# Three fields of one tile fetched row by row by SyncE, and a rewritten end part, in a DLRM tower

## The edit

For tile 14 (the second to last), three fields of 125,000 rows (29, 30, 31) are no longer gathered: SyncE reads each id into a register and starts a transfer of one row of 64 bytes, 384 in all, 33 ahead of its loop and 27 in each of 13 tiles. GpSimd skips these, and the three fields move to the first places of the second group. SyncE's order of loads changes. For the last tile the third chunk of pairs is summed by TensorE, not reduced by VectorE; VectorE's last pieces are summed in two reductions instead of four; TensorE's first steps after the loop change places, and so do two copies in ScalarE's window.

```diff
-LARGE = [f for f in range(F) if f not in SMALL]
+FETCHED = [29, 30, 31]
+FETCHED_TILE = TILES - 2
+LARGE = [f for f in range(F) if f not in SMALL + FETCHED]
+LARGE[7:7] = FETCHED
...
-TURN_SUMS = 2
+TURN_SUMS = 3
...
+FETCHES = [11] + [9] * (FETCHED_TILE - 1)
...
+            def fetch(k):
+                first = sum(FETCHES[:k])
+                for b in range(first, first + FETCHES[k]):
+                    _, rows = nc.values_load_multi_w_load_instructions(
+                        idx[b:b + 1, FETCHED_TILE, FETCHED[0]:FETCHED[0] + len(FETCHED)],
+                        engines=[mybir.EngineType.SP], min_val=0, max_val=VOCABS[FETCHED[0]] - 1,
+                        skip_runtime_bounds_check_because="an id is a row number of its table")
+                    for i, (f, row_of) in enumerate(zip(FETCHED, rows)):
+                        at = (PLACES[1] + i) * D
+                        sp.dma_start(emb[b:b + 1, FETCHED_TILE, at:at + D], tables[f][bass.ds(row_of, 1), :]
+                                     ).then_inc(fetched[i], 16)
+            sp.wait_ge(ids_loaded, 16)
+            sp.wait_ge(distance_made, stretches_done(1, len(STRETCHES) - 1))
+            load_gids(3)
+            fetch(0)
             for t in range(2, TILES):
-                if t + 1 < TILES:
-                    sp.wait_ge(distance_made, stretches_done(t - 1, len(STRETCHES) - 1))
-                    load_gids(t + 1)
                 sp.wait_ge(summed, chunks_done(t - 2, CHUNKS - 1))
                 load_dense(t)
+                if t + 2 < TILES:
+                    sp.wait_ge(distance_made, stretches_done(t, len(STRETCHES) - 1))
+                    load_gids(t + 2)
+                if t <= FETCHED_TILE:
+                    fetch(t - 1)
...
+                        if t == FETCHED_TILE and f in FETCHED:
+                            continue
...
-                dve.wait_ge(landed[1][place], lands * 16 * GROUPS[1])
+                if fetch:
+                    dve.wait_ge(landed[1][place], 16 * (lands * GROUPS[1] - len(FETCHED)))
+                    for field in fetched:
+                        dve.wait_ge(field, 16 * P)
+                else:
+                    dve.wait_ge(landed[1][place], lands * 16 * GROUPS[1])
...
-                piece(0).then_inc(last_made, 1)
-                dve.wait_ge(last_made, 1)
-                sum_pairs(t, place, SUM_AT, PAIR_AT[3] + 3 * row1)
+                piece(0)
                 piece(1).then_inc(made, 1)
-                dve.wait_ge(made, steps_done(t, GROUP1_STEP))
-                sum_pairs(t, place, PAIR_AT[3] + 3 * row1, 3 * P)
                 dve.wait_ge(e_copied, copies_done(t, 2))
                 circle(t, 1)
-                piece(2)
-                piece(3).then_inc(last_made, 1)
-                dve.wait_ge(last_made, 2)
-                sum_pairs(t, place, 3 * P, PAIR_AT[5] + 2 * row2)
+                piece(2).then_inc(last_made, 1)
+                dve.wait_ge(last_made, 1)
+                sum_pairs(t, place, SUM_AT, PAIR_AT[5] + row2)
+                piece(3)
                 piece(4)
                 last_group_inside(t).then_inc(last_made, 1)
-                dve.wait_ge(last_made, 3)
-                sum_pairs(t, place, PAIR_AT[5] + 2 * row2, N_PAIRS)
+                dve.wait_ge(last_made, 2)
+                sum_pairs(t, place, PAIR_AT[5] + row2, N_PAIRS)
...
             t = LAST_TILE
+            sum_chunk(t - 1, 0, 2, GROUP1_STEP)
             layer2(t - 2)
             layer3(t - 2)
-            sum_chunk(t - 1, 0, 2, GROUP1_STEP)
             turn_sums(t - 1, 0, TILES // 2)
...
             pe.wait_ge(z_copied, t + 1)
-            pe.wait_ge(z_summed, sums_done(t, 1))
-            turn(1, 2)
             add_chunks((0, 1))
+            sum_chunk(t, 1, 2, GROUP1_STEP)
             layer3(t - 1)
             pe.wait_ge(z_copied, t + 2)
             add_chunks((2,))
-            pe.wait_ge(z_summed, sums_done(t, 3))
+            pe.wait_ge(z_summed, sums_done(t, 1))
...
+                if before > 1:
+                    copy_y(t - 2)
                 if look:
                     copy_small(t + 1)
-                if before > 1:
-                    copy_y(t - 2)
```

More of the change, by code:

```diff
@@ L208, in dlrm_tower @@
         landed = [[sem(f"landed{g}_{i}") for i in range(2)] for g in range(len(GROUPS))]
+        fetched = [sem(f"fetched{i}") for i in range(len(FETCHED))]
         last_landed = [sem(f"last_landed{i}") for i in range(len(LAST_PIECES))]
@@ L461, in small_products @@
                 if after:
-                    dve.wait_ge(summed, chunks_done(t - 1, TURN_SUMS - 1))
+                    dve.wait_ge(summed, chunks_done(t - 1, 1))
                 nc.vector.tensor_tensor(
@@ L502, in sum_pairs, with window @@
                                         AX.X, ALU.add).then_inc(z_summed, 1)
-            def window(t, place, lands, before=1, look=True, last=False):
+            def window(t, place, lands, before=1, look=True, fetch=False, last=False):
                 small_products(t, before > 0)
@@ L515, in window @@
                 if before > 0:
-                    dve.wait_ge(summed, chunks_done(t - 1, 2))
+                    dve.wait_ge(summed, chunks_done(t - 1, TURN_SUMS - 1))
                     dve.wait_ge(z_summed, sums_done(t - 1, 1))
@@ L532, in window @@
                     dve.wait_ge(summed, chunks_done(t - 2, CHUNKS - 1))
-                sum_pairs(t, place, 3 * P, PAIR_AT[5])
+                sum_pairs(t, place, SUM_AT, PAIR_AT[5])
                 dve.wait_ge(landed[2][place], lands * 16 * GROUPS[2])
@@ L545, in piece @@
                     return group_with_before(t, g, first, n)
-                row1, row2 = GROUP_AT[1], GROUP_AT[2]
+                row2 = GROUP_AT[2]
                 dve.wait_ge(summed, chunks_done(t - 2, CHUNKS - 1))
-                piece(0).then_inc(last_made, 1)
-                dve.wait_ge(last_made, 1)
-                sum_pairs(t, place, SUM_AT, PAIR_AT[3] + 3 * row1)
+                piece(0)
                 piece(1).then_inc(made, 1)
-                dve.wait_ge(made, steps_done(t, GROUP1_STEP))
-                sum_pairs(t, place, PAIR_AT[3] + 3 * row1, 3 * P)
                 dve.wait_ge(e_copied, copies_done(t, 2))
                 circle(t, 1)
-                piece(2)
-                piece(3).then_inc(last_made, 1)
-                dve.wait_ge(last_made, 2)
-                sum_pairs(t, place, 3 * P, PAIR_AT[5] + 2 * row2)
+                piece(2).then_inc(last_made, 1)
+                dve.wait_ge(last_made, 1)
+                sum_pairs(t, place, SUM_AT, PAIR_AT[5] + row2)
+                piece(3)
                 piece(4)
                 last_group_inside(t).then_inc(last_made, 1)
-                dve.wait_ge(last_made, 3)
-                sum_pairs(t, place, PAIR_AT[5] + 2 * row2, N_PAIRS)
+                dve.wait_ge(last_made, 2)
+                sum_pairs(t, place, PAIR_AT[5] + row2, N_PAIRS)
             rest_after_first(0)
@@ L580, in _ @@
                 window(2 * j + 3, 1, j + 2, before=2)
-            window(TILES - 2, 0, TILES // 2, before=2)
+            window(TILES - 2, 0, TILES // 2, before=2, fetch=True)
             window(LAST_TILE, 1, TILES // 2, before=2, look=False, last=True)
```

## What the kernel has to compute

```python
e = jnp.stack([tbl_0[ids[:, 0]], tbl_1[ids[:, 1]], ..., tbl_31[ids[:, 31]]], axis=1)
z = jnp.sum(e[:, row, :] * e[:, col, :], axis=2)     # 496 pairs i < j
h = jnp.concatenate([z, dense_ctx], axis=1)
h = jnp.maximum(h @ W_top1 + b_top1, 0.0)            # 512 x 512
h = jnp.maximum(h @ W_top2 + b_top2, 0.0)            # 512 x 256
y = h @ W_top3                                       # 256 x 1
```

## Where the time went without the edit

| | |
|---|---|
| median of three runs | 597.8 us (597.46 to 598.89) |
| the profiled execution's own time | 597.52 us |
| its span | 595.7 us |
| TensorE matmuls busy | 278.3 us (47%) |
| VectorE busy | 251.0 us (42%) |
| GpSimd busy | 236.5 us (40%) |
| ScalarE busy | 146.4 us (25%) |
| mean granted clock of TensorE | 0.977 of 2.4 GHz |

### Its profile

The page is one execution under the profiler, slowest core; times in us unless marked ns, Lnnn a source line. Parts: engine busy times, 40 slices in busy tenths (PEclk is TensorE's granted clock), DMA queues, the critical chain, the costliest instruction groups (busy, mean ns, idle before and its releaser), DMA issues.

```text
span 595.7 us, 7362 instructions
## 1 busy us (share of the span) xinstructions
PE 278.3 (47%) x2721; PEld 260.9 (44%) x2721; DVE 251.0 (42%) x312; ACT 146.4 (25%) x311; POOL 236.5 (40%) x250
## 2 busy tenths in 40 slices
PE   0200001100000100000030389999999999999988
PEld 0200001100000000000020289999999999999977
DVE  7300000000000200000010298988988889888976
ACT  4600000000000000200000055555455544555222
POOL 6777777777777777777770000000000000000000
PEclk9999999999999999999995599999999999999999
DMA  6600000000000000000000011111100011100000
GB/s 174 209 7 7 7 7 7 7 7 7 8 7 7 8 7 6 6 6 6 6 6 1 0 40 40 39 40 38 38 16 23 38 38 38 38 38 1 1 1 2
DMA packets 19036, 14.51 MB, mean 24 GB/s; under 512 B 9727, under 2 KB 16461, under 8 KB 19022
## 3 DMA queue, kind: packets, MB, share of 16 engines
q1 hardware_dynamic: 10284, 11.69, 6.1%
q0 software_dynamic: 7680, 1.98, 3.4%
q10 hardware_dynamic: 1058, 0.66, 0.4%
HBM read 14.24 MB, written 0.08 MB: 24 GB/s over the span
## 4 chain that ended last, share of the span: by engine, by line
another core or an unknown queue 46%; PE 41%; issue 6%; DVE 3%; ACT 3%; ACTq 1%; DVEq 0%
PE bank L638 14%; PE bank L658 9%; PE bank L620 8%; PE bank L667 5%; PE bank L617 3%; PE bank L674 1%; DVE emb L453 1%; DVE prod L472 1%; ACT bank L795 1%; PE bank L749 1%; ACT parts L799 1%; DVE prod L463 0%; ACTq L283 0%; PE bank L645 0%
## 5 line engine op out<-in xcount | busy, mean ns | idle before, releaser
L359 POOL DMA_INDIRECT emb<-tbl,idx x240 | 235.3, 981 | 75.5 <-issue 74.5
L453 DVE TENSOR_REDUCE emb<-bank 128x480 f32 (+5 forms) x96 | 54.9, 588 | 320.2 <-remote 274.8
L617 PE MATMUL bank<-far_ten,named_ten 100*128 100x160 bf16 x160 | 39.1, 245 | 175.7 <-DVE emb L453 118.1
L620 PE MATMUL bank<-parts,onehot 125*128 125x160 bf16 (+1 forms) x816 | 86.9, 238 | 32.4 <-issue 32.4
L638 PE MATMUL bank<-ident,prod 128*128 128x128 f32 x752 | 96.8, 283 | 1.1 <-ACT named_eight L804 1.1
L617 PEld LDWEIGHTS bank<-far_ten,named_ten 100*128 (+1 forms) x160 | 16.1, 100 | 182.4 <-issue 149.8
L472 DVE TENSOR_TENSOR prod<-emb,bank 128x1904 f32<-128x1904 f32 (+5 forms) x51 | 94.2, 1848 | 0.0
L638 PEld LDWEIGHTS bank<-ident,prod 128*128 128x128 f32 x752 | 90.7, 196 | 1.5 <-ACT named_eight L804 1.3
L620 PEld LDWEIGHTS bank<-parts,onehot 125*128 125x128 bf16 x816 | 66.9, 102 | 37.9 <-issue 37.4
L658 PE MATMUL bank<-zT,w_sb 128*128 128x128 f32 x480 | 63.6, 276 | 1.4 <-ACT zT L852 1.4
L658 PEld LDWEIGHTS bank<-zT,w_sb 128*128 128x128 f32 x480 | 58.2, 192 | 1.8 <-ACT zT L852 1.8
(11 more groups left out here) (69 smaller groups left out, 135.1 us busy)
## 6 DMA issues: line engine op xcount, KB each, us to landing
gids<-small_ids_f SPq DMA_DIRECT2D x16, 544.0 KB
emb<-tbl,idx POOLq DMA_INDIRECT x240
w_sb<-w SPq DMA_DIRECT2D x1, 1024.0 KB
w_sb<-w SPq DMA_DIRECT2D x1, 512.0 KB
tab<-tbl SPq DMA_DIRECT2D x7, 56.0 KB
tab<-tbl SPq DMA_DIRECT2D x5, 70.0 KB
tab<-tbl ACTq DMA_DIRECT2D x5, 70.0 KB
z_last<-dense SPq DMA_DIRECT2D x16, 8.0 KB
```

Source lines behind the costliest of these rows:

```text
L359: nc.gpsimd.indirect_dma_start(emb[:, t, at:at + D], None, tables[f], bass.IndirectOffsetOnAxis(ap=idx[:, t, f:f + 1], axis=0)).then_inc(d ...
L453: nc.vector.tensor_reduce(emb_at(t, SMALL_PLACE + first, n).rearrange("p a x -> p (a x)"), bank[:, LOOK_BANK + r % 2, 0:width_of(r)].rearr ...
L617: nc.tensor.matmul(look, named[0:rows, bass.ts(t, P)], far[0:rows, field * w:(field + 1) * w], start=True, stop=False)
L620: mm = nc.tensor.matmul(look, onehot[:, place, i, :], parts[:, k, CAND_AT[i] * D:CAND_AT[i + 1] * D], start=False, stop=(k == PARTS - 1))
```

## Measured

New time over old: 1.098, so slower.

The changed kernel takes 657.15 us (median of 8 runs, 655.78 to 657.72) against 598.02 us for the kernel before: a ratio of 1.098, 95% interval [1.0968, 1.0995], 59 us slower.

A forecast was written before the change was run, and what follows sets the result against it. The prediction took GpSimd's gathers to bound the kernel up to 339 us and TensorE, at 16.09 us a tile, from there. Sum: 597.8 - 4.2 (gathers) + 0.8 (end) = 594.4 us, range 591.0 to 603.0.

The forecast's parts named there:

- SyncE's budget: SyncE, each tile: 27 transfers take 10.0 us of 16.09 us, leaving some 5 us for register loads and addresses; tight.
- The slack of a tile: SyncE's loop: about one tile of slack, since the ids are loaded a window ahead.
- The slower path it named: SyncE over 13 tiles: 0.75 us an id, 20.3 us a tile, about 632 us; chance of any slower outcome 0.28.
- The gathers: GpSimd's first stretch: three gathers fewer at 1.40 us end it 4.2 us sooner, and TensorE's stretch begins that much sooner.
- The end part: TensorE at the end: added third-chunk sum (2.05 us), earlier sum moved into a 0.92 us gap, 0.3 us for copies; net +0.8 us.

## Looking back

### Why the prediction was wrong

The main cause: SyncE needs 2.24 us for a row of three fetched fields, 20.2 us for the nine rows of a tile and 21.3 us with its loads, while TensorE needs 16.09 us a tile. It became the slowest engine of the steady stretch, for 13 tiles. With the same transfers at row numbers fixed in the program, so without id reads and addresses, the kernel took 594.54 us instead of 657.15 us; with all 240 gathers back and no row transfers 598.63 us.

**SyncE's budget: the step that failed.** The prediction saw that 27 ids a tile have to fit into 16.09 us, priced an issue at 0.37 us, and found some 5 us left for 27 reads and their arithmetic, 0.2 us an id. It called that tight, and then entered nothing for it. What the runs show: a transfer alone takes less than was priced, 0.30 us; but with its read and address an id takes 2.24 / 3 = 0.75 us, so reads and arithmetic take 0.45 us an id, more than twice what was left. 27 x 0.45 = 12.2 us a tile was the mis-sized term, against the 5 us of room. By the rows of the kernel after, 8.5 us of it are the nine reads (9 x 0.94) and the rest the addresses. The 0.2 us an id was only what was left over, divided by 27: the kernel before reads no id into a register, so none of its rows had a duration for that. With reads and addresses gone the kernel took 594.54 us, against the 594.4 us of a sum that had put them at nothing.

A read of one id took 0.50 us (with one field fetched instead of three) and a read of three 0.94 us. From these two sizes one can estimate 0.22 us for each further register and some 0.28 us for the read itself. The Trainium skill's page "Runtime: NRT & Kernel Launch", section "Instruction fetch mechanics", puts a load of a register at "~200 ns/register". The slope here is close to it, but by that figure alone the two reads would take 0.2 and 0.6 us, an estimate; they measured 0.50 and 0.94 us, and the measurement decides.

**The slack of a tile.** The prediction counted the early load of the ids as one tile of slack. Little of it showed: between SyncE's dense loads of tile 2 and tile 15 lay 69.0 us more than before, the overrun of all 13 tiles, and only 6.4 us came back after that, as the stretch from there to the end took 32.1 us instead of 38.5 us. Nor would earlier loads have saved it, as the last of the 384 transfers must land before VectorE can multiply tile 14. With the loads taken off SyncE and issued by GpSimd, the tiles ran 16.1 us apart and VectorE still waited 53.14 us for the fetched rows; the kernel took 646.05 us.

**The slower path it named** was this one: 0.75 us for each id, 20.3 us a tile, about 632 us. Its price for an id was the measured one, though no row stood behind it. The 632 us came out 25 us low because the tile's two loads, with the gaps between them, add about 1.1 us a tile (13 x 1.1 = 14 us), and because a tile of slack (16 us) was taken off; the 6.4 us at the end go the other way, which makes 24 of the 25 us. It was given as the exception, with a chance of 0.28 for all slower outcomes and the range ending at 603 us, and that choice was the error.

**The gathers: the size held.** 3 x 1.40 us was forecast; the pick of VectorE that ends the first stretch came at 335.32 instead of 339.47 us, 4.15 us sooner. Of this 3.5 us reached the first steady tile. With one field fetched, one gather fewer, that pick came at 337.77 us, 1.70 us sooner, and the kernel took 597.02 us. But 1.40 us is an average up to that pick, and the spacing of the issues only in part of the stretch: from 100 to 180 us they stood 1.25 us apart, before as after.

**The end part: not contradicted.** +0.8 us was forecast; with the row transfers alone undone and all gathers back the kernel took 598.63 us, 1.0006 [0.9997, 1.0016] of before, so -0.2 to +1.0 us, which does not tell it from zero. In that run's trace the chunk sum does fill the gap of 0.92 us ahead of layer 2, and from the start of the layer 1 matmuls ahead of that gap to TensorE's last matmul it takes 26.6 us instead of 26.2 us.

**Contention** was not forecast, and in the steady stretch it is not there: the transfers at fixed row numbers left TensorE's tiles at 16.09 us, and transfers with id reads, with the loads issued by GpSimd, left them at 16.1 us. The Trainium skill's page "SBUF — State Buffer", section "SBUF: two separate sides", says "Engine ports and AXI ports are **disjoint**", so that transfers and compute don't slow each other; the tiles of both runs agree.

### What to carry to other kernels

When work moves to an idle engine, add up that engine's instructions per tile, each with a duration from a row, and compare the sum with the tile's period: idle over the whole span says nothing of whether the new work fits where it is put. An instruction without a row (here the register read, 0.94 us for three ids) needs a bound before it is entered as "fits", and while the margin is smaller than that unknown, the overrun times the number of tiles belongs into the likeliest case. And ask what stands behind the new work in its engine's order, and which deadline its last piece has: both can carry the same delay.

### What the runs showed that was not expected

While GpSimd gathers, SyncE's instructions are slow too: the 33 transfers ahead of the loop took 147.8 us, 4.5 us each, against 0.72 us each later; with fixed rows 33 took 44.1 us, 1.34 us each, against 0.30 us later. It looks like a pace for each instruction: around 71 us in the kernel after the two address instructions and the issue of one transfer start 1.4 us apart (70.6, 72.0, 73.4 us), where an address instruction later takes 0.04 us. At ten instructions to a row of three (one read, then two address instructions and an issue for each transfer) that makes 14 us, and 3 x 4.5 = 13.5 us were measured. GpSimd's gathers stood 1.25 to 1.40 us apart. Why the paces are so alike is open.

TensorE's granted clock from 32 to 180 us was 0.50 in the profile of the kernel after (the level of 1.2 GHz) and 1.00 (2.4 GHz) in that of the kernel before, with TensorE nearly idle in both. Per stretch, with busy time by engine, then the clock, the DMA share and GB/s; before and after:

```profile
32.00:180.00 148.00, 11.83 (x70) 7.90 (x70) 2.99 (x5) 0.00 (x0) 112.03 (x119) 1.00 0.07 7
```

```profile
32.00:180.00 148.00, 11.64 (x69) 7.91 (x70) 2.99 (x5) 0.00 (x0) 112.01 (x119) 0.50 0.07 7
```

It has no part in the result: the kernel with fixed rows had the clock at 0.50 from 30 to 340 us as well, and was the fastest of all. Nor does the change decide it: over 19 executions of the kernel before, the mean clock was 0.734 in eight (597.62 to 598.35 us) and 0.971 to 0.977 in the others (597.23 to 599.04 us). In the steady stretch, from 350 to 550 us, the kernel after was granted 0.92 and the kernel before 1.00; TensorE was busy for 172.69 us of it instead of 199.88 us, as the tiles waited on SyncE.
